# A third butterfly stage on VectorE, with the shift, the normalization and the stores moved to other engines

### What does this kernel compute?

```python
xn    = layernorm(x)                        # rows of 1024
B, C  = xn @ W2 + b2, xn @ W3 + b3          # 16 columns each
delta = softplus(xn @ W1 + b1)
s     = xn * delta * sum(B * C, axis=-1, keepdims=True)
xh    = xn @ H                              # 1024-point Hadamard, / 32
scale = clip(max|xh| over the row, 1e-5) / 7
xq    = clip(round(xh / scale), -8, 7) * scale
g     = silu(xq @ ternary(weight).T)
out   = x + s * g
```

### What does the change do?

The butterfly gets a third stage, and the Hadamard matrix on TensorE shrinks from 256x256 to 128x128. VectorE's shift goes to ScalarE, ScalarE's normalization (from tile 4 on) to GpSimd, where it waits for the third butterfly stage of another tile, after which VectorE issues its product; the row of ones, nm and ncc also go to GpSimd. Stores are issued in SyncE's queue. The order within a stage changes on all engines, and so does the order of the prologue (loads, weight preparation, first tiles), which is not shown.

```diff
-            def xh(t): ...
-                for a in range(4):
-                    for k in range(2):
-                        last = pe.matmul(psH[:, a * 256:(a + 1) * 256],
-                                         wq[t % 2][:, (2 * a + k) * 128:(2 * a + k + 1) * 128],
-                                         Hs[:, k * 256:(k + 1) * 256], start=(k == 0), stop=(k == 1))
+                for a in range(KC):
+                    sl = slice(a * 128, (a + 1) * 128)
+                    last = pe.matmul(psH[:, sl], wq[t % 2][:, sl], Hs[:, 0:128], start=True, stop=True)
 ...
+            def sums1(t):                                    # VectorE, the third stage
+                u3 = uw[:].rearrange("p (a b n) -> p a b n", a=4, b=2)
+                w3 = wq[t % 2][:].rearrange("p (a b n) -> p a b n", a=4, b=2)
+                dv.wait_ge(vV, t + 1)
+                if t >= 2:
+                    dv.wait_ge(pH, t - 1)
+                dv.tensor_tensor(w3[:, :, 0, :], u3[:, :, 0, :], u3[:, :, 1, :], ALU.add)
+                dv.tensor_tensor(w3[:, :, 1, :], u3[:, :, 0, :], u3[:, :, 1, :], ALU.subtract).then_inc(vW, 1)
-                dv.memset(xnT[t % NXT][0:1, 0:128], 1.0).then_inc(vON, 1)
 ...
-                dv.tensor_scalar(xqb[t % 2][:], xqm[t % 2][:], -160.0, -1.0, ALU.add, ALU.mult).then_inc(vSH, 1)
+                ac.activation(xqb[t % 2][:], xqm[t % 2][:], AF.Copy, scale=-1.0, bias=160.0).then_inc(aSH, 1)
 ...
             for c in range(C0, nt + LAG + 1):                # VectorE, conditions left out
-                bcdot(c); absmax(c + F - 1); butterfly(c + F)
-                times_delta(c - 1); times_gate(c - 1 - LAG); shift(c + F - 1); product(c - 1 - LAG)
-                stats(c + F + 3); negscale(c); aggr(c + F + 3); negmean(c + F + 2)
+                row_max(c + F - 1); sums4(c + F, 0); neg_scale(c + F - 1); sums4(c + F, 1)
+                neg_inverse(c + F - 1); times_delta(c - 1); sums2(c + F); times_gate(c - 1 - LAG)
+                sums1(c + F); product(c - 1 - LAG)
+                stats(c + F + 4); copy_c(c + 1); aggr(c + F + 4); dot_bc(c + 1)
 ...
             for c in range(C0, nt + LAG):                    # ScalarE, conditions left out
-                round_q(c + F - 1); exp_z(c); normal(c + F + 1); softplus(c); rstd(c + F + 2); gate(c - LAG)
+                round_q(c + F - 1); exp_z(c); shift(c + F - 1); log_var(c + F + 3); softplus(c)
+                gate_exp(c - LAG); inv_std(c + F + 3); gate_log(c - LAG); gate_out(c - LAG)
 ...
+            def normal(t):                                   # GpSimd
+                g.wait_ge(gNM, t - TX + 1)
+                if t >= NXN:
+                    g.wait_ge(vQ, t - NXN + 1)
+                g.tensor_scalar(xn[t % NXN][:], xb[t % NX][:], rs[t % 4][:], nm[t % 4][:],
+                                ALU.mult, ALU.add).then_inc(gXN, 1)
 ...
+            for c in range(C0, nt):                          # GpSimd, conditions left out
+                dot_scale(c); feature0_one(c + F); neg_mean(c + F + 2)
+                g.wait_ge(vW, c + F + 1)
+                normal(c + F + 2)
+                t = c - 1 - LAG
+                g.wait_ge(vP, t + 1)
                 g.tensor_tensor(p[t % NP][:], xb[t % NX][:], p[t % NP][:], ALU.subtract).then_inc(gD, 1)
-                g.dma_start(out=out_hbm[t * 128:(t + 1) * 128, :], in_=p[t % NP][:]).then_inc(sST[t % NP], 16)
 ...
             for c in range(C0, nt):                          # SyncE's queue, waits and conditions left out
-                transpose xn(c + F + 1); transpose xqb(c + F - 1); load(c + XL)
+                transpose xqb(c + F - 1); load(c + XL); transpose xn(c + F + 2); store p(c - 1 - LAG)
```

More of the change, by code:

```diff
@@ L26 @@
 NXN = F + 3
-NXT = F + 2
+NXT = F + 3
 NQT = F + LAG + 1
@@ L36, with _hadamard128_packed @@
 XS = (2, 3)
-def _hadamard256_packed():
+def _hadamard128_packed():
     h = np.array([[1.0]], dtype=np.float64)
-    while h.shape[0] < 256:
+    while h.shape[0] < 128:
         h = np.block([[h, h], [h, -h]])
-    h = (h / 32.0).astype(np.float32)
-    packed = h.reshape(2, 128, 256).transpose(1, 0, 2).reshape(128, 512)
-    return np.ascontiguousarray(np.concatenate([packed, np.eye(128)], axis=1)).astype(np.float16)
+    return np.ascontiguousarray(np.concatenate([h / 32.0, np.eye(128)], axis=1)).astype(np.float16)
 def build_nc(nt=NT):
@@ L92, in build_nc @@
         uv = S("uv", [128, DM], F16)
+        uw = S("uw", [128, DM], F16)
         wq = [S(f"wq{i}", [128, DM], F16) for i in range(2)]
@@ L185, in _, with turn_xn @@
                 load(t)
-            for c in range(C0, nt):
[L187 to L193, removed]
+            def turn_xn(t):
+                sp.wait_ge(gXN, t - TX + 1)
+                if t >= NXT:
+                    sp.wait_ge(pZ, t - NXT + 1)
+                sp.dma_start(out=T3(xnT[t % NXT]), in_=T3(xn[t % NXN]), transpose=True).then_inc(sXNT[t % NXT], 16)
+            turn_xn(TX)
+            for c in range(C0, nt):
                 t = c + F - 1
                 if TQ <= t < nt:
-                    sp.wait_ge(vSH, t + 1)
+                    sp.wait_ge(aSH, t + 1)
                     if t >= NQT:
@@ L202, in _ @@
                     load(c + XL)
+                if c + F + 2 < nt:
+                    turn_xn(c + F + 2)
+                t = c - 1 - LAG
+                if t >= 0:
+                    sp.wait_ge(gD, t + 1)
+                    sp.dma_start(out=out_hbm[t * 128:(t + 1) * 128, :], in_=p[t % NP][:]).then_inc(sST[t % NP], 16)
             sp.wait_ge(vD, 1)
@@ L255, in bcm @@
                 wait_xnt(pe, t)
-                pe.wait_ge(vON, t + 1)
+                pe.wait_ge(gON, t + 1)
                 if t == 0:
@@ L280, in turn @@
                     sl = slice(ic * 128, (ic + 1) * 128)
-                    pe.matmul(psO[b][:, sl], tgt[oc % 2][:, sl], Hs[:, 512:640], start=True, stop=False)
-                    last = pe.matmul(psO[b][:, sl], tlt[oc % 2][:, sl], Hs[:, 512:640], start=False, stop=True)
+                    pe.matmul(psO[b][:, sl], tgt[oc % 2][:, sl], Hs[:, 128:256], start=True, stop=False)
+                    last = pe.matmul(psO[b][:, sl], tlt[oc % 2][:, sl], Hs[:, 128:256], start=False, stop=True)
                 last.then_inc(pT, 1)
@@ L288, in turn_x @@
                     sl = slice(ic * 128, (ic + 1) * 128)
-                    last = pe.matmul(psO[b][:, sl], xn[t % NXN][:, sl], Hs[:, 512:640], start=True, stop=True)
+                    last = pe.matmul(psO[b][:, sl], xn[t % NXN][:, sl], Hs[:, 128:256], start=True, stop=True)
                 last.then_inc(pX, 1)
             def turn_q(t, b):
-                pe.wait_ge(vSH, t + 1)
+                pe.wait_ge(aSH, t + 1)
                 for ic in range(KC):
                     sl = slice(ic * 128, (ic + 1) * 128)
-                    last = pe.matmul(psO[b][:, sl], xqb[t % 2][:, sl], Hs[:, 512:640], start=True, stop=True)
+                    last = pe.matmul(psO[b][:, sl], xqb[t % 2][:, sl], Hs[:, 128:256], start=True, stop=True)
                 last.then_inc(pQ, 1)
@@ L317, in _ @@
             xh(0)
+            bcm(0)
             turn_x(1, 1)
-            bcm(0)
             pe.wait_ge(aXT, 1)
@@ L323, in _ @@
             turn(0, 1)
+            pe.wait_ge(aXT, 3)
+            turn(1, 0)
             pe.wait_ge(aTE, 1)
-            turn(1, 1)
+            turn_q(0, 1)
+            pe.wait_ge(aTE, 2)
+            turn(2, 0)
+            pe.wait_ge(aQT, 1)
+            turn(3, 1)
             xh(1)
[L327 to L330, removed]
+            z1_first()
             pe.wait_ge(aTE, 3)
-            turn_q(0, 0)
-            z1_first()
+            turn_x(3, 0)
             pe.wait_ge(aTE, 4)
             turn_q(1, 1)
-            pe.wait_ge(aQT, 1)
+            xh(2)
+            pe.wait_ge(aXT, 4)
             turn(4, 0)
-            xh(2)
+            bcm(1)
             pe.wait_ge(aQT, 2)
             turn(5, 1)
-            bcm(1)
             pe.wait_ge(aTE, 5)
@@ L345, in _ @@
             turn(7, 1)
-            pe.wait_ge(aTE, 7)
-            turn_x(3, 0)
             z1(1, 0)
@@ L370, in _, with log_var @@
             ac.preload_act_table_set("natural_log_exp_and_others")
-            def rstd(t):
+            def log_var(t):
                 if t == 0:
@@ L376, in rstd, with inv_std @@
                 ac.activation(lnv[t % 2][:], mv[t % 4][:, 1:2], AF.Ln, bias=ceps[:]).then_inc(aLV, 1)
+            def inv_std(t):
                 ac.wait_ge(aLV, t + 1)
                 ac.activation(rs[t % 4][:], lnv[t % 2][:], AF.Exp, scale=-0.5).then_inc(aRS, 1)
+            def rstd(t):
+                log_var(t)
+                inv_std(t)
             def normal(t):
                 ac.wait_ge(vNM, t + 1)
-                if t >= NXN:
-                    ac.wait_ge(vQ, t - NXN + 1)
                 ac.activation(xn[t % NXN][:], xb[t % NX][:], AF.Identity,
@@ L401, in round_q, with shift @@
                 if t >= 2:
```

(229 more changed lines are left out.)

15 lines of the change are left out of this document (8 added, 7 removed).

### What does the profiler show before the change?

How to read it: one execution, slowest core, us unless ns; L and a number is a source line. 1 busy time by engine, 2 the same in 40 slices (tenths; PEclk the granted TensorE clock), 3 DMA queues, 4 the chain that set the end, 5 groups by cost and what they waited for, 6 DMA issues and landing times.

```text
span 311.0 us, 6307 instructions; the slowest of 8 cores (309.6 to 311.0 us)
## 1 busy us (share of the span) xinstructions
PE 276.4 (89%) x1715; PEld 143.4 (46%) x1715; DVE 271.1 (87%) x689; ACT 271.3 (87%) x323; POOL 99.9 (32%) x85
## 2 busy tenths in 40 slices
PE   0265868999999999999999999999999999999990
PEld 0153554455555454445454444454554544555440
DVE  2489999899899999999999999998999999878676
ACT  1496697999999999999999998999999999997883
POOL 8520000033333333333323333333333333343430
PEclk9997799999999999999999999999999999999996
DMA  6999983557887777778776777877776445564333
GB/s 166 272 279 165 287 227 124 131 116 202 200 191 203 198 195 201 188 199 191 199 198 186 194 203 204 202 200 190 178 176 174 118 122 137 136 122 118 108 130 135
DMA packets 73238, 55.69 MB, mean 179 GB/s; under 512 B 62579, under 2 KB 62835, under 8 KB 73204
## 3 DMA queue, kind: packets, MB, share of 16 engines
q1 hardware_dynamic: 66148, 32.16, 46.4%
q0 software_dynamic: 7056, 23.14, 22.1%
HBM read 25.46 MB, written 16.78 MB: 136 GB/s over the span
## 4 chain that ended last, share of the span: by engine, by line
DVE 41%; PE 26%; issue 17%; DMA 8%; POOL 3%; ACT 2%; DVEq 2%; ACTq 0%; POOLq 0%
PE psO L249 12%; PE psZ L234 10%; DVE st L514 9%; DVE mx L542 8%; DMA W1c<-w 8%; DVE qd L575 4%; DVE qd L570 3%; DVE uv L529 3%; PE psH L272 3%; DVE uv L530 2%; DVE wq L537 2%; DVE bc L560 1%; DVE nsa L544 1%; POOL W1c L713 1%; DVE cw L558 1%
## 5 line engine op out<-in xcount | busy, mean ns | idle before, releaser
L744 POOL TENSOR_TENSOR p<-xb,p 128x1024 f32<-128x1024 f32 x30 | 70.6, 2352 | 173.1 <-DVE p L582 173.1
L249 PE MATMUL psO<-ternT,xqT 128*128 128x512 bf16 x512 | 120.5, 379 | 0.0
L234 PE MATMUL psZ<-W1c,xnT 128*128 128x512 bf16 x496 | 112.1, 379 | 0.0
L234 PEld LDWEIGHTS psZ<-W1c,xnT 128*128 128x128 f16 x496 | 48.4, 98 | 52.4 <-issue 0.6
L249 PEld LDWEIGHTS psO<-ternT,xqT 128*128 128x128 bf16 x512 | 47.7, 97 | 53.2
L514 DVE BATCH_NORM_STATS2 st<-xb 128x6 f32<-128x512 f32 x64 | 40.7, 674 | 7.5 <-DMA xb<-x 7.5
L403 ACT ACTIVATE xqm<-psH,c,ninv 128x1024 bf16<-128x1024 f32 x32 | 38.5, 1203 | 4.5 <-DVE ninv L546 3.0
L542 DVE TENSOR_REDUCE mx<-psH 128x1 f32<-128x1024 f32 x32 | 39.1, 1223 | 2.2 <-PE psH L272 1.6
L582 DVE SCALAR_TENSOR_TENSOR p<-psO,ncc,qd 128x1024 f32<-128x1024 f32 x31 | 39.4, 1272 | 0.8 <-DVE qd L575 0.5
L384 ACT ACTIVATE xn<-xb,nm,rs 128x1024 f16<-128x1024 f32 x32 | 39.5, 1239 | 0.0
L424 ACT ACTIVATE sg<-lo 128x1024 f16<-128x1024 f32 x31 | 32.8, 1057 | 4.7 <-ACT lo L420 0.4
(11 more groups left out here) (80 smaller groups left out, 248.0 us busy)
## 6 DMA issues: line engine op xcount, KB each, us to landing
xb<-x SPq DMA_DIRECT2D x30, 512.0 KB, 4.7
out<-p POOLq DMA_DIRECT2D x30, 512.0 KB, 4.4
p<-wf POOLq DMA_DIRECT2D x4, 512.0 KB, 13.6
W1c<-w POOLq DMA_DIRECT2D x8, 256.0 KB, 21.0
xb<-x POOLq DMA_DIRECT2D x2, 512.0 KB, 12.3
wfx<-wf POOLq DMA_DIRECT2D x2, 512.0 KB, 27.5
eo<-wf POOLq DMA_DIRECT2D x1, 512.0 KB, 17.4
lo<-wf POOLq DMA_DIRECT2D x1, 512.0 KB, 25.8
```

Source lines behind the costliest of these rows:

```text
L234: last = pe.matmul(psZ[:, h * 512:(h + 1) * 512], xnT[t % NXT][:, ic * 128:(ic + 1) * 128], W1c[ic][:, h * 512:(h + 1) * 512], start=(ic = ...
L249: last = pe.matmul(o[:, h * 512:(h + 1) * 512], xqT[t % NQT][:, ic * 128:(ic + 1) * 128], ternT[:, ic * DM + h * 512:ic * DM + (h + 1) * 512],
L744: g.tensor_tensor(p[t % NP][:], xb[t % NX][:], p[t % NP][:], ALU.subtract).then_inc(gD, 1)
```

### How long did it take before?

| what | value |
|---|---|
| median of three runs | 313.8 us |
| the profiled execution's own time | 312.52 us |
| its span, slowest core | 311.0 us |
| busy, share of the span | TensorE 89%, VectorE 87%, ScalarE 87%, GpSimd 32% |
| busy between 100 and 150 us | TensorE 49.94, VectorE 46.87, ScalarE 47.38, GpSimd 18.14 us |
| granted TensorE clock between 60 and 280 us | 1.00 |
| DMA engines busy between 100 and 150 us | 0.79, 194 GB/s |
| DMA queues, share of the span of 16 engines | SyncE's 46.4%, GpSimd's 22.1% |
| VectorE's small instructions, mean | memset of ones 165 ns, ncc 190 ns, nm 194 ns, nsa 154 ns, ninv 163 ns |
| GpSimd's subtraction, mean | 2352 ns |
| store of a tile, from issue to landing, median | 4.4 us |

### What was predicted before the run?

Three engines, TensorE, VectorE and ScalarE, were taken to share the 8.12 us tile limit and fall to about 7.7 us, 7.75 with jitter; 0.37 us times about 28 tiles saves 10.4 us, giving 303.5 us, range 299 to 311.

### What happened to the run time?

Run time went down by 2.5%.

The changed kernel takes 306.19 us, the median of four runs (306.11 to 306.31), against 313.93 us for the kernel before beside it: a ratio of 0.9754 with a 95% interval of 0.9737 to 0.9771, or 7.7 us less. The profiled executions, of which the one of the kernel before was a run of its own, differ a little less, 306.31 against 312.52 us, with spans of 304.5 and 311.0 us. Only runs in the chip's faster state are compared; one run, of the kernel with the product for B and C moved, was in the slower one (322.76 us beside 296.57 to 296.64, with a granted clock of 0.89 and 0.90 on its two slowest cores).

A forecast was written before the change was run, and what follows sets the result against it.

The forecast's parts named there:

- TensorE gives back 0.43 of 0.87 us: Hadamard product psH on TensorE: halved columns save about 0.43 of its 0.87 us, so TensorE needs about 7.7 us a tile.
- TensorE has no gap: TensorE in a mid-run tile: claimed full through the 8.12 us, psH followed 0.87 us after its start by the next product.
- added and removed passes cancel: VectorE: two half passes of 0.42 us gained against a 0.41 us shift and three instructions of 0.17 to 0.19 us lost.
- filled dependency gaps: VectorE: alternating instructions fill about four gaps of 0.1 to 0.2 us, 0.4 to 0.5 us, leaving 7.6 to 7.7 us.
- ScalarE at 7.5 us: ScalarE per tile: gives up the 1.24 us normalization, takes the shift at 1.05 us, needs about 7.5 us.
- The three limits fall together: TensorE, VectorE and ScalarE: all three limits on a tile were to fall to about 7.7 us.
- jitter costs 0.05 us: Steady tile: some jitter between three nearly equal engines, so 7.75 us was taken over about 7.7 us.
- 28 tiles, prologue unchanged: Whole run: saving counted over about 28 steady tiles, with prologue and tail unchanged though the prologue is reordered.
- the forecast 10.4 us: Whole run: total saving predicted, 0.37 us a tile times about 28 steady tiles.
- The feared ending: GpSimd's normalization outlasts its product, slowing VectorE or holding the shared queue: half a microsecond a tile, 328 us; chance of slower 0.12.

### Why the prediction came out right in direction and too large in size

Main cause. The change made the kernel faster by 7.7 us, from 313.9 to 306.2 us, because two of its parts work together. VectorE set the old pace: its instructions followed each other through 8.12 us a tile, as the chain that ended last in the kernel before shows between 100 and 125 us (start, duration, what; the starts of the two row maxima, mx, are a tile apart):

```profile
107.04 1.19 DVE mx L542
...
113.10 1.27 DVE st L514 x2
...
115.16 1.19 DVE mx L542
```

With the third butterfly stage put into the old kernel alone, VectorE needed 8.99 us a tile and the kernel took 334.9 us. ScalarE was close behind in the old kernel: with the stage put in alone it waited 0.94 of the 8.99 us for VectorE, which leaves 8.05 us of its own, so the change had to relieve both. The moves to other engines and the new order free VectorE and ScalarE; with them, but without the third stage, TensorE sets the pace at 7.98 us and the kernel takes 310.4 us beside 312.8 for the old one. The third stage then halves the columns of one TensorE product and brings 7.81 us. So the relief is worth 0.14 us a tile, and the third stage 0.17 on top. Which of the moves and of the changes of order make the relief was not tried apart.

Where the rest went. The third stage takes 0.43 us off TensorE (7.98 to 7.55 us of its own work), and 0.26 of it turns into a wait. The small product for B and C stands between the halves of psO and writes into psZ, which has one buffer, so it waits for ScalarE's exponential of psZ. That exponential stands behind the gate and the rounding, and the gate started when the previous psO was complete. This round through ScalarE and TensorE takes 7.81 us. It was already there without the third stage, where TensorE's 7.98 us covered it. With the product moved behind the second half of psO, the kernel took 296.6 us at 7.55 us a tile, a ratio of 0.9484 to the kernel before, where the changed kernel has 0.9754.

The same wait stood in the kernel before, as its timeline shows (start, duration, engine, line, instruction):

```profile
174.62 1.89 PE L249 MATMUL psO<-ternT,xqT 128*128 128x512 bf16 x8
...
175.34 1.02 ACT L408 ACTIVATE ez<-psZ 128x1024 f32<-128x1024 f32 x1
...
176.50 0.35 PE L262 MATMUL psZ<-W23s,xnT 128*128 128x32 bf16 x8
...
176.70 1.89 PE L249 MATMUL psO<-ternT,xqT 128*128 128x512 bf16 x8
```

The first half of psO and what comes behind it take 1.88 us (174.62 to 176.50), the second half 1.72 us (176.70 to 178.42, where the next psH starts): 0.16 us were idle, until the exponential had ended at 176.36. It cost nothing there, since VectorE needed its 8.12 us anyway.

Point by point:

- TensorE gives back 0.43 of 0.87 us: right, the distance from psH to the next product is now 0.45 us. The Trainium skill, TensorE: Matmul & The Clock Gate (section "Wait — 56ns, not 53.3ns?"), gives 55.6 ns from start to start for warm matmuls of 128 columns and 215.7 for 512. The trace agrees: 0.45 us for eight is 56 ns, and 3.45 us for the sixteen of psZ is 216 ns, at a granted clock of 1.00, the 2.4 GHz level.
- "TensorE has no gap", so 8.12 less 0.43 makes 7.7 us: this step failed. Its steps before add up to 3.45 + 1.72 + 0.20 + 1.72 + 0.87 = 7.96 us, and 0.16 us of the 8.12 were idle, hidden in a busy row, as shown above. Its own need after the change is 7.54 us, and the wait for the exponential grew to 0.27 us instead of going away.
- VectorE: added and removed passes cancel, and filled dependency gaps leave 7.6 to 7.7 us. Right in kind, too timid in size: it ran at 7.81 us with 0.40 to 0.58 us of waiting for psH, and it kept up at 7.55 us when the wait was gone.
- ScalarE at 7.5 us, with the shift priced like the softplus pass: right. The shift takes 1054 ns, the softplus pass 1050, and 7.81 less a wait of 0.28 us is 7.53.
- The three limits fall together and jitter costs 0.05 us: the pace came out close, 7.81 for 7.75 us, but by luck, as the allowance for jitter stood where a wait was missing from the sum. There was hardly any jitter: from one exponential of psZ to the next nearly every tile of the loop took 7.75 to 7.81 us, and two took 8.08. All three engines waited, and what bound them was a round through two of them. Adding up each engine by itself cannot find it.
- 28 tiles, prologue unchanged: the prologue failed. The loop has 31 steps from the first exponential to the last, and they fell from 258.9 to 250.3 us, averaged over the eight cores. But the first exponential came 2.0 us later (42.1 for 40.1 us, one profiled run each). VectorE does three third stages and one more tile's statistics before the loop. With all else changed but without the third stage the first exponential came at 41.5 us, with the third stage alone in the old kernel at 42.0, and in the two other runs that keep the whole prologue (the moved product, the stores on GpSimd) at 41.6. So the new order and the stage each delay it by more than a microsecond when alone; the delays do not add up, and their shares stay open. Loop and prologue together make 8.6 less 2.0 = 6.6 us of the forecast 10.4, near the 6.5 us between the profiled spans; the medians differ by 7.7.
- The feared ending, GpSimd's normalization too slow beside the product: it takes 1.20 us where the product takes 1.28, and GpSimd still waited 1.85 us a tile before it. The stores' queue is no main cause: put back on GpSimd, it left the pace at 7.81 us, and the kernel took 306.1 us beside 312.8 for the old one; by the intervals a share of nothing to 2.7 us is possible and stays open.

### What carries over to other kernels?

Work out each engine's need from the distances between starts, without its waits, and then follow the single buffers: a buffer that is written by one engine and read by another makes a round, and its length is a limit of its own, even where no engine is full. When a change takes time off the engine that sets the pace, ask which round was just hidden below it. The Trainium skill, Perfetto Trace Analysis (section Optimization Strategy), reads the same gap that repeats over a stretch as a sign that SBUF or PSUM for the next tile may be lacking. The trace agrees in part: the gap of 0.27 us came from the one buffer of psZ, but an instruction moved by one place removed it without a second buffer.

### What did the runs show of the hardware?

GpSimd's pass over 128 x 1 elements for the negative mean took 256 to 740 ns, mostly 737, where VectorE needed 194 ns and GpSimd's own 128 x 1 product for ncc took 192. In the kernel without the third stage its median is 485 ns. In the timeline the passes of 485 ns and more stand beside VectorE's half-precision passes with two inputs. With the stores on GpSimd, where the product for ncc starts at other moments, it took 180 to 790 ns itself; the longest, too, stood beside such a pass of VectorE. The Trainium skill, GPSIMD Engine Reference (section Specifications), says that GpSimd shares its SBUF interfaces with VectorE and that VectorE's instructions with two SBUF inputs are among those that contend. That would fit, but no run here isolates it. The 1.20 us pass of the normalization, which stands beside a product that reads PSUM, kept its length in every kernel that had it.
